# Graph polynomial on one core: the weights applied to x ahead of the sums, turns as TensorE transposes, and x read through the block ring

## What was changed

The polynomial is written as nested products. In the first row of blocks x (its columns, loaded as four quarters through the block ring) is multiplied with all four weight combinations (`w_x`, 64 x 256); the results are kept in `raw`, `operand` and `total`. The sums that gather later need no weights, so each turn is a `nc.tensor.transpose` with a unit matrix, and VectorE adds the parts. `x_rows` and the per-row loads of `x_turned` go, as do most of GpSimd's setup, ScalarE's copy `t1_raw`, and `add_share` in the first sweep. The diff, cut to its core:

```diff
-SPLIT_US, PLAIN_US, PAIR_US = 2.8, 1.8, 3.5
+SPLIT_US, PLAIN_US, PAIR_US, X_US = 2.8, 1.8, 3.5, 1.8
...
+    p.x_order = [1, 2, 3, 4, 0] + list(range(5, nb))
+    p.x_quarters = [Block(0, c, "x") for c in range(4)]
+    for c, b in enumerate(p.x_quarters):
+        last = max(p.x_order.index(r) for r in range(4 * c, 4 * c + 4))
+        b.last_use = ("x", last + 1)
+        ends[id(b)] = (last + 1) * (PLAIN_US + X_US)
     for row in p.down + p.up:
         use_row(row)
+    for c, b in enumerate(p.x_quarters):
+        at = max(0, 4 * c - 2) + c
+        loads.insert(at, (b, loads[at][1]))
...
@@ sync
-                if k % nb == 0 and k < nb * nb:
-                    r = k // nb
-                    if r >= 2:
-                        sp.wait_ge(s_turned, p.down[r - 2].sums.turn + 1)
-                    sp.dma_start(x_turned[:, r % 2, :], x_cols[:, r * wide:(r + 1) * wide]).then_inc(s_xt[r % 2], 16)
...
+                if b.kind == "x":
+                    sp.dma_start(a_ring[low, b.slot, :], x_cols[:, 4 * b.c * wide:4 * (b.c + 1) * wide]
+                                 ).then_inc(s_slot[b.slot], 16)
@@ scalar
-            for c in range(4):
-                part = slice(c * nb // 4, (c + 1) * nb // 4)
-                act.dma_start(raw[:, part], x_rows[:, part]).then_inc(s_x[c], 16)
-            for s in (low, high):
-                act.dma_start(w_all[s], weights.rearrange("k f g -> f k g")).then_inc(s_weights, 16)
+            act.dma_start(w_all[:], weights.rearrange("k f g -> f k g")).then_inc(s_weights, 16)
...
-                if row.sweep == DOWN:
-                    act.wait_ge(s_turned, row.sums.turn + 1)
-                    if row.r:
-                        act.wait_ge(s_again, row.r)
-                        act.wait_ge(s_operand, row.r)
-                    act.activation(t1_raw[:], turned[:, p.banks[row.sums.turn][0], :, feat:P], ACT.Copy
-                                   ).then_inc(s_t1_raw, 1)
...
+            for n, r in enumerate(p.x_order):
+                act.wait_ge(s_x_turned, n + 1)
+                act.activation(raw[:, r], x_banks(n)[0][:, :, 0:feat], ACT.Copy).then_inc(s_x_act, 1)
+                act.activation(operand[:, r, :, 0].rearrange("p t s f -> p t (s f)"), x_banks(n)[1], ACT.Copy
+                               ).then_inc(s_x_act, 1)
@@ gpsimd
+                nc.gpsimd.tensor_tensor(stage[:, r % 2], operand[:, r, :, 0], operand[:, r, :, 1], ALU.add
+                                        ).then_inc(s_stage, 1)
@@ tensor, turn
-                if row.sweep == DOWN:
-                    pe.wait_ge(s_xt[row.r % 2], 16 * (row.r // 2 + 1))
-                    for t in range(tiles):
-                        nc.tensor.matmul(turned[:, bank, t, 0:feat], x_turned[:, row.r % 2, t * P:(t + 1) * P], w_x[:],
-                                         start=t == 0, stop=False, skip_group_check=True)
...
-                    last = nc.tensor.matmul(turned[:, bank, t, 0:n], turn_in[:, place, t * P:(t + 1) * P], w[:],
-                                            start=t == 0 and row.sweep != DOWN, stop=False, skip_group_check=True)
+                    last = nc.tensor.transpose(turned[:, bank, t, :], turn_in[:, place, t * P:(t + 1) * P], unit[:])
@@ tensor, again
-                    pe.wait_ge(s_t1_raw, row.r + 1)
+                    pe.wait_ge(s_taken, row.sums.turn + 1)
...
-                source = t1_raw if row.sweep == DOWN else raw[:, row.r]
+                source = v2_raw if row.sweep == DOWN else raw[:, row.r]
@@ tensor
+            def multiply_x(n):
+
+                r = p.x_order[n]
+                quarter = p.x_quarters[r // 4]
+                if n >= 2:
+                    pe.wait_ge(s_x_act, 2 * (n - 1))
+                    pe.wait_ge(s_x_dve, 2 * (n - 1))
+                once(s_ready, "ready", 2)
+                pe.wait_ge(s_slot[quarter.slot], quarter.landed)
+                for k, bank in enumerate(x_banks(n)):
+                    for t in range(tiles):
+                        at = r % 4 * wide + t * P
+                        last = nc.tensor.matmul(bank[:, t, :], a_ring[low, quarter.slot, at:at + P],
+                                                w_x[:, 2 * k:2 * k + 2].rearrange("f k g -> f (k g)"), start=t == 0,
+                                                stop=False, skip_group_check=True)
+                last.then_inc(s_x_turned, 1)
...
+                    if row.sweep == DOWN and row.r == 0 and k < nb:
+
+                        upto = p.x_order.index(min(k + 2, nb - 1)) + 1
+                        while n_x[0] < upto:
+                            multiply_x(n_x[0])
+                            n_x[0] += 1
@@ vector, post of the first sweep
-                    dve.wait_ge(s_t1_raw, r + 1)
-                    nc.vector.tensor_copy(operand[:, r, :, 0, 1, :], t1_raw[:])
+                    dve.wait_ge(s_stage, r + 1)
+                    if r:
+                        dve.wait_ge(s_again, r)
+                    nc.vector.tensor_tensor(v2_raw[:], stage[:, r % 2, :, 1], turned[:, bank, :, 0:feat], ALU.add)
                     dve.drain()
-                    rest_of(r, 1, t1_raw[:]).then_inc(s_operand, 1)
-                    dve.wait_ge(s_total, r + 1)
-                    add_share(r, row.sums.turn).then_inc(s_taken, 1)
+                    nc.vector.tensor_tensor(v2_raw[:], v2_raw[:], turned[:, bank, :, feat:P], ALU.add
+                                            ).then_inc(s_taken, 1)
+                    dve.drain()
+                    nc.vector.tensor_copy(operand[:, r, :, 0, 1, :], v2_raw[:])
+                    dve.drain()
+                    rest_of(r, 1, v2_raw[:]).then_inc(s_operand, 1)
```

More of the change, by code:

```diff
@@ L27 @@
 OPEN = 4
-FILLED = 17
+FILLED = 3
 LONE_TURN, LONE_SIDE = 7, 6
-SPLIT_US, PLAIN_US, PAIR_US = 2.8, 1.8, 3.5
+SPLIT_US, PLAIN_US, PAIR_US, X_US = 2.8, 1.8, 3.5, 1.8
 @dataclass
@@ L102 @@
     closing: list = field(default_factory=list)
+    x_order: list = field(default_factory=list)
+    x_quarters: list = field(default_factory=list)
     done_at: dict = field(default_factory=dict)
@@ L273, in plan, with chebyshev_program @@
     return p
-def chebyshev_program(nc: bass.Bass, a_blocks, x_rows, x_cols, weights, bias, out):
+def chebyshev_program(nc: bass.Bass, a_blocks, x_cols, weights, bias, out):
     nb, _, _, _, wide = a_blocks.shape
@@ L306, in chebyshev_program @@
         again_in = sb("again_in", [P, 2, wide])
-        x_turned = sb("x_turned", [feat, 2, wide])
-        t1_raw = sb("t1_raw", [P, tiles, feat])
+        stage = sb("stage", [P, 2, tiles, 2, feat])
+        v2_raw = sb("v2_raw", [P, tiles, feat])
         h = sb("h", [P, 2, tiles, feat])
@@ L316, in chebyshev_program @@
         bias_all = sb("bias_all", [P, feat])
[L317 to L325, removed]
+        w_all = sb("w_all", [feat, 4, feat])
+        w_x = sb("w_x", [feat, 4, feat])
+        unit = sb("unit", [P, P])
         acc = psum("acc", [P, 2, wide])
@@ L330, in chebyshev_program @@
         spare = psum("spare", [P, 2, wide])
-        s_x = [sem(f"s_x{c}") for c in range(4)]
         s_weights = sem("s_weights")
         s_bias = sem("s_bias")
-        s_xt = [sem(f"s_xt{c}") for c in range(2)]
+        s_x_turned = sem("s_x_turned")
+        s_x_act = sem("s_x_act")
+        s_x_dve = sem("s_x_dve")
+        s_stage = sem("s_stage")
         s_filled = sem("s_filled")
@@ L344, in chebyshev_program @@
         s_x_operand = sem("s_x_operand")
-        s_total = sem("s_total")
         s_operand = sem("s_operand")
@@ L351, in chebyshev_program @@
         s_taken = sem("s_taken")
-        s_t1_raw = sem("s_t1_raw")
         s_raw = sem("s_raw")
@@ L370, in group_bank, with x_banks @@
                     4: acc[part, 0], 5: acc[part, 1], 6: side[part, 0], 7: spare[part, 0]}[j]
+        def x_banks(n):
+            if n % 2 == 0:
+                return turned[:, 0], turned[:, 1]
+            return [spare[:, k].rearrange("p (t n) -> p t n", t=tiles) for k in range(2)]
         def side_of(row):
@@ L388, in freed @@
             kind, count = b.last_use
-            return {"split": s_low, "plain": s_plain, "again": s_again}[kind], count
+            return {"split": s_low, "plain": s_plain, "again": s_again, "x": s_x_turned}[kind], count
         def place_free(sums):
@@ L401, in _ @@
         def _(sp):
-            for k, b in enumerate(p.loads):
-                if k % nb == 0 and k < nb * nb:
-                    r = k // nb
-                    if r >= 2:
-                        sp.wait_ge(s_turned, p.down[r - 2].sums.turn + 1)
-                    sp.dma_start(x_turned[:, r % 2, :], x_cols[:, r * wide:(r + 1) * wide]).then_inc(s_xt[r % 2], 16)
+            for b in p.loads:
                 if b.frees:
                     sp.wait_ge(*freed(b.frees))
-                sp.dma_start(a_ring[:, b.slot, :], a_blocks[b.r, b.c].rearrange("p t i -> p (t i)")
-                             ).then_inc(s_slot[b.slot], 16)
+                if b.kind == "x":
```

(115 more changed lines are left out.)

## The program it belongs to

```python
def _L0_gnn_ref(x, L_tilde, weights, bias):      # K = 3
    T_prev = x
    out = T_prev @ weights[0]
    T_curr = L_tilde @ x
    out = out + T_curr @ weights[1]
    for k in range(2, K + 1):
        T_next = 2.0 * (L_tilde @ T_curr) - T_prev
        out = out + T_next @ weights[k]
        T_prev, T_curr = (T_curr, T_next)
    return out + bias

def _L1_gnn_ref(t, x, A):
    Ax = A @ x
    outer = 0.01 * jnp.sum(x * Ax, axis=1, keepdims=True)
    return 1.0 - 0.1 * x - outer

x = _layernorm(x + _L0_gnn_ref(x, adj, L0_gnn_weights, L0_gnn_bias), axis=-1)
x = _layernorm(x + _L1_gnn_ref(L1_gnn_t, x, adj), axis=-1)
```

## Baseline

| what | before |
|---|---|
| time, median of 3 | 1744.85 us |
| the profiled execution: time, span | 1743.76 us, 1742.0 us |
| TensorE busy | 1662.4 us (95%) |
| VectorE busy | 1027.0 us (59%) |
| ScalarE busy | 816.5 us (47%) |
| GpSimd busy | 47.3 us (3%) |
| moved by DMA | 676.70 MB, mean 388 GB/s |
| chain that ended last, by engine | PE 82%, DMA 12%, DVE 3%, ACT 1% |

### Its profile

The page is one execution under the profiler, slowest core; times in us unless marked ns, Lnnn a source line. Parts: engine busy times, 40 slices in busy tenths (PEclk is TensorE's granted clock), DMA queues, the critical chain, the costliest instruction groups (busy, mean ns, idle before and its releaser), DMA issues.

```text
span 1742.0 us, 18964 instructions
## 1 busy us (share of the span) xinstructions
PE 1662.4 (95%) x7600; PEld 1065.2 (61%) x7600; DVE 1027.0 (59%) x1114; ACT 816.5 (47%) x877; POOL 47.3 (3%) x85
## 2 busy tenths in 40 slices
PE   5889999999999999899999999999999999999986
PEld 1234555566677777678888886456566666666432
DVE  0012333445677787688888884576565655676355
ACT  0012223344566676577777774254444544565210
POOL 4200000000000000000000000000000000000000
PEclk9999999999999999999999999999999999999998
DMA  9999999999999998689999999899999999999996
GB/s 378 413 411 408 407 413 412 412 410 409 412 413 403 391 353 332 247 329 366 362 375 375 369 368 363 354 421 381 399 419 422 420 420 412 423 415 417 419 421 265
DMA packets 96680, 676.70 MB, mean 388 GB/s; under 512 B 11344, under 2 KB 13392, under 8 KB 14928
## 3 DMA queue, kind: packets, MB, share of 16 engines
q1 hardware_dynamic: 93152, 671.13, 95.3%
q10 hardware_dynamic: 3440, 4.36, 0.8%
HBM read 673.35 MB, written 2.10 MB: 388 GB/s over the span
## 4 chain that ended last, share of the span: by engine, by line
PE 82%; DMA 12%; DVE 3%; ACT 1%; issue 1%; DVEq 0%; SPq 0%; ACTq 0%
PE acc L584 19%; PE acc L586 18%; PE acc L588 18%; DMA a_ring<-a_blocks 12%; PE acc L596 8%; PE spare L609 6%; PE side L596 3%; PE turned L667 2%; PE side L609 2%; DVE a_low L767 1%; PE turned L609 1%; PE turned L699 1%; PE acc L609 1%; PE turned L660 1%; ACT a_high L431 1%
## 5 line engine op out<-in xcount | busy, mean ns | idle before, releaser
L767 DVE TENSOR_TENSOR a_low<-a_ring,a_high 128x1024 fp32r<-128x1024 f32 x708 | 850.5, 1226 | 320.6 <-ACT a_high L431 302.3
L431 ACT ACTIVATE a_high<-a_ring 128x1024 fp32r<-128x1024 f32 x708 | 735.3, 1058 | 434.6 <-PE acc L588 231.0
L584 PE MATMUL acc<-a_high,operand 128*128 128x512 f32 x1416 | 565.7, 400 | 25.2 <-DVE a_low L767 18.0
L586 PE MATMUL acc<-a_low,operand 128*128 128x512 f32 x1416 | 554.6, 392 | 0.0
L588 PE MATMUL acc<-a_high,operand 128*128 128x512 f32 x1416 | 554.2, 391 | 0.0
L584 PEld LDWEIGHTS acc<-a_high,operand 128*128 128x128 f32 x1416 | 267.6, 189 | 115.2 <-DVE a_low L767 33.9
L596 PE MATMUL acc<-a_ring,raw 128*64 128x512 f32 x640 | 300.5, 603 | 26.5 <-DMA a_ring<-a_blocks 26.4
L596 PE MATMUL side<-a_ring,raw 128*64 128x512 f32 x696 | 312.9, 603 | 0.0
L588 PEld LDWEIGHTS acc<-a_high,operand 128*128 128x128 f32 x1416 | 267.4, 189 | 57.6
L586 PEld LDWEIGHTS acc<-a_low,operand 128*128 128x128 f32 x1416 | 268.0, 189 | 52.7
L596 PEld LDWEIGHTS acc<-a_ring,raw 128*64 128x64 f32 x640 | 80.9, 137 | 185.1 <-issue 128.3
(11 more groups left out here) (80 smaller groups left out, 611.9 us busy)
## 6 DMA issues: line engine op xcount, KB each, us to landing
a_ring<-a_blocks SPq DMA_DIRECT2D x638, 1024.0 KB, 11.5
x_turned<-x_cols SPq DMA_DIRECT2D x16, 128.0 KB, 18.5
raw<-x_rows ACTq DMA_DIRECT2D x4, 512.0 KB, 8.1
out<-total ACTq DMA_DIRECT2D x8, 256.0 KB, 9.5
w_all<-weights ACTq DMA_DIRECT2D x2, 64.0 KB, 20.0
bias_all<-bias ACTq DMA_DIRECT2D x1, 32.0 KB, 24.1
```

The lines of the kernel that those rows point to most:

```text
L431: act.activation(a_high[:, n % HALVES, :], a_ring[:, b.slot, part], ACT.Copy).then_inc(s_high, 1)
L584: nc.tensor.matmul(acc[:, row.place, :], rounded, a_high[:, n % HALVES, part], start=first and t == 0, stop=False, skip_group_check=True)
L586: nc.tensor.matmul(acc[:, row.place, :], rounded, a_low[:, n % HALVES, part], start=False, stop=False, skip_group_check=True)
L767: nc.vector.tensor_tensor(a_low[:, n % HALVES, :], a_ring[:, b.slot, part], a_high[:, n % HALVES, :], ALU.subtract).then_inc(s_low, 1)
```

## Forecast, written ahead of the run

DMA was taken to bind early, TensorE from about the first sweep's eighth row through the second sweep, both in the third. Terms -8 - 15 - 5 + 8 - 2 + 4 = -18 us gave 1727 us; forecast 1728 us, range 1711 to 1748 us.

## Timing with the edit

About level: a run takes 0.19% less time than it did.

The changed kernel takes 1741.76 us (median of 16 runs, 1739.67 to 1748.11), against 1745.48 us for the kernel before in the same comparison. The ratio is 0.9981, with a 95% interval of 0.9973 to 0.9989: faster by 0.19%, or 3.7 us. Forecast were 1728 us and a range from 1711 to 1748 us, that is 17 us less.

The account below looks back on a forecast made before the run.

Parts of the forecast that it names:

- The products with x in the first row: First row: eight 128-wide multiplications per 512 nodes make 4.0 us a block against 2.55 us of DMA; about 8 us stall remains.
- The value for the repeated block: Last rows of the first sweep: the value comes from VectorE behind a half's rounding and subtraction; some 4 us of waits.
- A turn as transposes: Every turn, 1.09 us as fp32 multiplications, saves an estimated 0.5 us; 31 turns in the TensorE-bound part return 15 us.
- The turns of the third sweep: Third sweep: 36 more shortened turns, but with the DMA at its rate they count for only 5 us saved.
- The four multiplications with x per row that go: TensorE, late first sweep: removing them saves 1.03 us a row over about eight rows, 8 us.
- The small loads of x: Loads of x: rows no longer loaded return nothing at the start; later pieces of columns that go return 2 us.
- the first term: The sum's -8 us: multiplications with x removed from TensorE, 1.03 us a row over about eight rows.

## Afterwards

### Why the prediction was wrong

The change made the kernel 3.7 us faster (1741.76 us against 1745.48 us), where about 17 us were forecast. The main cause is that two new losses of 13 us each, both in work that the change put on the path, take back nearly all that the transposes and the loads return. The forecast had put these losses at 8 and 4 us. With the new products with x left out the kernel took 1728.1 us (13.6 us less), with the value for the repeated diagonal block made one item earlier it took 1728.56 us (13.2 us less), and with both 1717.97 us (23.8 us less).

Point by point:

- The products with x in the first row, of which the ring of nine slots for blocks was to hide all but 8 us: the mechanism was right, the size was not. In a row of plain blocks TensorE has about 1.7 us of work to 2.55 us of DMA; the products make it about 3.8 us. At the start they also ran at the lower clock up to 18.3 us (3.78 and 3.41 us where a later group takes 2.0 us), which the forecast left out. TensorE ended the first row 18.9 us later than before (15.4 us of it by the products), the ring had no free slot for the next loads, and the DMA fell to 309 GB/s from 40 to 70 us, where it had 408. The last block of the second row landed 12.7 us late. Since the DMA sets the pace of the first eight rows, TensorE's slack there does not bring it back. Measured by leaving the products out: 13.6 us.
- The value for the repeated block (the diagonal block, which is multiplied once more after its row's turn), counted as 4 us, is the term that was wrong by most: 13.2 us. VectorE now makes this value, in place of ScalarE. The forecast put it behind one rounding and one subtraction of half a block, 2.3 us. In the trace it stood behind five subtractions in a row, 6.08 us, and a turn that was over at 612.7 us was answered only at 618.8 us; TensorE waited 10.5 us for the value in four places, 3.3 us before. One position earlier in the plan it stood behind three subtractions, and the waits were 2.3 us. What the prediction left out altogether is the clock behind such a wait: after 3.36 us idle most of the next eight multiplications ran at the lower of the clock's two levels, 1.2 instead of 2.4 GHz (0.85 us apart instead of 0.43). This happened behind three of the four waits, for 3.4 us and so at a cost of about 1.7 us each time.
- A turn as transposes, put at 0.5 us less, an estimate: right for one turn. Four transposes take 0.59 us, the eight recorded pieces before took 1.09 us. The Trainium skill says on the page "Perfetto Trace Analysis", section "Transposes", that logical transposes should be transposes and not a standard matmul; the trace agrees, with a factor of 1.85 for a whole turn. Of the 20 us counted for all turns 15.0 were there, 5 us too few: with every turn put back as a multiplication the kernel took 1756.79 us.
- The turns of the third sweep, counted as 5 of these 20 us because the DMA is at its rate there: right. With these turns and those of the closing groups put back alone the kernel took 1747.43 us, 5.7 us more. So it is the turns ahead of the third sweep that were counted too high, 15 us where 9.3 us were there. In the changed kernel TensorE led by 4.3 us at the end of that sweep, and the next blocks landed no earlier than before.
- The four multiplications with x per row that go, counted as 8 us: the traces bear the 1.03 us a row out, though no run measures what they are worth at the end. In rows 9 to 11 TensorE gains 2.0 us a row, which is this 1.03 us and twice 0.5 us for the transposes; with every turn put back as a multiplication it still gains 1.0 us a row there.
- The small loads of x, counted as 2 us: too low. While the DMA sets the pace each takes 1.3 us of it, about four times what its bytes need, and the packets beside it are slower. The kernel before took 1738.79 us without 14 of the 16, 7.1 us less.

With the measured sizes the sum is -8 - 15.0 - 7.1 + 13.6 + 13.2 = -3.3 us, against -3.7 us measured. The agreement is closer than the terms allow: each measured one is good to some 2 to 3 us, the two losses taken out together gave 3 us less than their sum, about 1 us of the 13.2 us is wait that the kernel before had as well (3.3 us against the 2.3 us that are left), and the first term was not run by itself. A third loss, 3.3 us at the start of the third sweep, is about 1 us when either of the two is taken out, so that it may be counted in both.

### What to carry to other kernels

Where a ring of buffers couples a stage held by the DMA to TensorE, work put into a short stretch is hidden only up to the depth of the ring; count the stretch's own sum against that depth, not the sweep's mean. When a hand-over moves to another engine, look at what stands ahead of it in that engine's order: here a single position in the plan was worth 13.2 us, more than the 8.2 us of idle time it removed, because TensorE's clock was at its lower level for 3.4 us behind three of the waits. And a saving is worth only what the stage that binds next lets through: 36 shorter turns, 18 us of TensorE, brought 5.7 us.

### What the hardware showed that was not expected

Fourteen small loads in pieces of 2 KB, 0.3% of the bytes, cost 7.1 us of 1745.9. From 200 to 400 us the mean packet of 8 KB took 321 ns with them and 314 ns without, and the rate went from 411 to 421 GB/s.

A wait of 3.36 us was followed by multiplications at the lower clock, whereas the waits of at most 1.4 us for the same value in the kernel before were not (granted clock 1.00 from 560 to 710 us). The length of the wait alone does not settle it: a wait of 2.79 us for this value at 569 us was not followed by a fall, while with every turn put back as a multiplication one of 2.29 us at 575 us was. In that run the clock fell behind the long waits as well, so the transposes are not what lowers the clock. Its windows around two such waits:

```profile
615.00:640.00 25.00, 21.64 (x96) 13.67 (x95) 14.05 (x17) 12.37 (x14) 0.02 (x1) 0.93 0.70 277
667.00:692.00 25.00, 21.65 (x97) 14.78 (x94) 14.91 (x18) 12.65 (x14) 0.00 (x0) 0.93 0.62 247
```

How long TensorE stays at the lower clock at the start of the kernel differs between executions of nearly the same program. In the first 30 us the changed kernel and the one with every turn put back do the same work; the third group of products, begun at 18.3 us in both, took 2.07 us in the one and 3.71 us in the other, where the full clock came at 26.6 us, and the first row ended 3.9 us later. In the kernel before, TensorE has gaps in the first row that can take up such a delay (it is busy for 23.42 of the first 40 us); in the changed kernel it has none from 7.5 us on.
